# Row copies written by ScalarE in four pieces, routing moved up by two steps

**Profile.** One profiled execution on the slowest core, in us unless ns is written; L12 is line 12 of the kernel. 1 busy time (PEld: TensorE's weight loads), 2 busy tenths in 40 slices (PEclk: granted clock), 3 DMA queues, 4 the chain that ended last, 5 costly groups with the idle time before them and its releaser, 6 DMA issues.

```text
span 786.3 us, 14802 instructions
## 1 busy us (share of the span) xinstructions
PE 661.9 (84%) x3963; PEld 518.1 (66%) x3964; DVE 452.0 (57%) x1530; ACT 393.4 (50%) x1483; POOL 387.9 (49%) x419
## 2 busy tenths in 40 slices
PE   4899898988898988898732099999999999999575
PEld 4477566665565665566521088888898888899364
DVE  3566666766676766677636045555555555555175
ACT  2477566666666666566510055555555555555000
POOL 1221345564445565444542556666666676666200
PEclk9999999999999999999965599999999999999798
DMA  9999444323444423444458556555555555542598
GB/s 280 252 218 194 150 134 154 124 88 136 134 140 147 138 87 125 138 140 135 129 167 250 165 143 166 164 165 159 167 167 166 148 173 166 160 106 63 211 425 327
DMA packets 84024, 131.70 MB, mean 167 GB/s; under 512 B 13955, under 2 KB 69723, under 8 KB 81632
## 3 DMA queue, kind: packets, MB, share of 16 engines
q1 hardware_dynamic: 68640, 97.68, 44.1%
q0 software_dynamic: 15360, 33.74, 11.6%
HBM read 70.20 MB, written 52.76 MB: 156 GB/s over the span
## 4 chain that ended last, share of the span: by engine, by line
PE 41%; DMA 23%; POOL 19%; issue 10%; DVE 5%; SPq 1%; ACT 1%; POOLq 0%; DVEq 0%
POOL rows L480 15%; DMA wdn<-xrow 12%; PE pE L1073 7%; PE pS L1073 7%; DMA rows<-wdn,slots 5%; PE pY L1095 5%; PE pM L1095 5%; DMA wdn<-parts 4%; PE pT L1065 3%; PE pQ L1065 2%; POOL wdn L488 2%; PE pQ L947 2%; DVE wdn L743 1%; PE pR L1085 1%; PE pZ L1085 1%
## 5 line engine op out<-in xcount | busy, mean ns | idle before, releaser
L515 POOL DMA_INDIRECT parts<-scratch,idt x192 | 188.9, 984 | 99.4 <-issue 83.6
L480 POOL DMA_INDIRECT rows<-wdn,slots x120 | 125.3, 1045 | 113.7 <-DVE wdn L709 78.3
L868 DVE TENSOR_SCALAR idt<-xt,skip 128x1 int32<-128x1 f32 x192 | 41.0, 214 | 148.3 <-ACT act_ L622 148.3
L488 POOL TENSOR_TENSOR wdn<-wdn 128x256 f32<-128x256 f32 x64 | 47.1, 736 | 115.3 <-DVE wdn L729 114.7
L594 ACT ACTIVATE wdn<-pS,wdn 128x128 f32<-128x128 f32 x256 | 90.3, 371 | 23.0 <-DVE wdn L743 23.0
L1073 PE MATMUL pE<-wgu,xtT 128*128 x384 | 79.6, 330 | 0.0
L1073 PE MATMUL pS<-wgu,xtT 128*128 x384 | 78.8, 328 | 0.0
L963 PEld LDWEIGHTS pS<-wdn 128*128 128x128 f32 x512 | 67.2, 191 | 15.4 <-issue 13.5
L947 PE MATMUL pQ<-wdn 96*128 96x512 f32 x128 | 72.8, 651 | 0.4 <-ACT wdn L587 0.4
L617 ACT ACTIVATE xtT<-pQ 128x256 f32<-128x256 f32 x96 | 37.0, 385 | 68.7 <-PE pQ L1065 68.2
L1018 PE MATMUL pY<-wdn 128*128 128x256 f32 x256 | 67.6, 387 | 0.3 <-ACT wdn L555 0.3
(11 more groups left out here) (189 smaller groups left out, 1360.3 us busy)
## 6 DMA issues: line engine op xcount, KB each, us to landing
xt<-rows SPq DMA_DIRECT2D x192, 129.0 KB, 2.2
wdn<-xrow SPq DMA_DIRECT2D x15, 1024.0 KB, 6.2
wgu<-in_w_gu SPq DMA_DIRECT2D x16, 768.0 KB, 4.8
wgu<-parts SPq DMA_DIRECT2D x12, 1024.0 KB, 19.6
rows<-xt SPq DMA_DIRECT2D x8, 1032.0 KB, 11.2
wdn<-parts SPq DMA_DIRECT2D x4, 1024.0 KB, 29.0
parts<-scratch,idt POOLq DMA_INDIRECT x192, 2.9
wdn<-in_w_down SPq DMA_DIRECT2D x7, 384.0 KB, 6.4
```

Source lines behind the costliest of these rows:

```text
L480: nc.gpsimd.indirect_dma_start(rows.ap(), bass.IndirectOffsetOnAxis(ap=slots[:, a, k:k + 1], axis=0), outrow[a][:, k, :], None).then_inc(S ...
L488: nc.gpsimd.tensor_tensor(qs[:, gg % 2, :, LAT:P], ropet[:, 0], ropet[:, 1], ALU.add).then_inc(S["rope_set"][gg], 1)
L515: nc.gpsimd.indirect_dma_start(parts.ap(), bass.IndirectOffsetOnAxis(ap=idt[:, t % XB:t % XB + 1], axis=0), yt[:, p, :], None, bounds_chec ...
```

**Old kernel.**

| what | us |
|---|---|
| time, median of 3 (788.01 to 790.76) | 790.08 |
| the profiled execution, its time | 788.16 |
| the profiled execution, its span | 786.3 |
| PE busy | 661.9 (84%) |
| VectorE (DVE) busy | 452.0 (57%) |
| ScalarE (ACT) busy | 393.4 (50%) |
| GpSimd (POOL) busy | 387.9 (49%) |
| chain of waits: GpSimd's sends, L480 | 15% |
| chain of waits: DMA `wdn<-xrow`, the row copies | 12% |
| chain of waits: DMA `rows<-wdn,slots`, landing of sends | 5% |

**Task.**

```python
x = x + attention(layernorm(x), ctx, seg)
h = layernorm(x)                            # a row of 256 per token
probs = softmax(h @ W_router)               # 64 experts
top_w, top_idx = top_k(probs, 8)
top_w = top_w / sum(top_w)
# each chosen expert e of a token: (silu(h @ W_gate[e]) * (h @ W_up[e]) * top_w) @ W_down[e]
x = x + sum over the 8 chosen experts
```

**Change tried.**

- The row copies: before, SyncE issued one DMA that read `xrow` eight times into `outrow`. Now ScalarE computes the norm again from `xall`, with scale `rstd` and bias `shift`, and writes two of the eight copies with one instruction; four such pieces fill a buffer, two in step 3 of the batch loop (two batches behind), one in step 0 and one in step 1 of the next.
- `xrow` itself, for the router alone, is written by ScalarE in step 3 one batch behind, where VectorE wrote it in step 0 two batches behind; its transposes and their eviction move with it.
- Logits and top-8 go from step 1 to 0, ranks, slots and the picking of weights from steps 2 and 3 to step 1, the sum of weights to step 2, the filling of weights and numbers to step 3.
- GpSimd sends three copies in step 3, three in step 0 and two in step 1, where it sent them in steps 0, 1 and 2; for the batches from 13 on 4 and 4. Each group waits for the pieces that it needs.

```diff
-            def copy_rows(b, d):
-                a = own(b, d)
-                sp.wait_ge(S["xrow_set"], after(b, d))
...
-                    need(sp, S["sent"], at(b, d) * (TOPK * 16))
-                sp.dma_start(outrow[a][:, :, 0:D], xrow[:, :].unsqueeze(1).to_broadcast([P, TOPK, D])).then_inc(S["xcopy_set"], 16)
...
+                pool.wait_ge(S["xcopy_set"], at(b, d) * PIECES + choices[-1] // (TOPK // PIECES) + 1)
+                passed(pool)
...
+                d = -2 if g == 3 else -3
+                if g != 2 and live(b, d) and not own(b, d):
+                    some = (4, 4, 0) if isinstance(b, int) and b + d >= NB - 3 else (3, 3, 2)
+                    i = (g + 1) % NG
+                    if some[i]:
+                        send(b, d, range(sum(some[:i]), sum(some[:i + 1])))
...
-            for b in range(NB + 1, NB + 3):
-                send(b, -3, range(TOPK))
+            send(NB + 1, -2, range(TOPK))
...
+            def row_copies(b, d, first, end):
+
+                a = own(b, d)
+                each = TOPK // PIECES
+                if first == 0:
+                    act.wait_ge(S["shift2_set"], after(b, d))
+                    if a or (isinstance(b, int) and b + d == 0):
+                        act.wait_ge(S["prefilled"], 9 * 16)
+                    if not a:
+                        need(act, S["sent"], at(b, d) * (TOPK * 16))
+                for i in range(first, end):
+                    nc.scalar.activation(outrow[a][:, i * each:(i + 1) * each, 0:D],
+                                         xall[:, bass.ds(at(b, d), 1), :].to_broadcast([P, each, D]), ACT.Identity,
+                                         bias=shift[:, bass.ds(at(b, d), 1)], scale=rstd[:, bass.ds(at(b, d), 1)]
+                                         ).then_inc(S["xcopy_set"], 1)
...
+                ending = isinstance(b, int) and b >= NB
+                if not ending and g == 3 and live(b, -2):
+                    row_copies(b, -2, 0, 2)
+                late = isinstance(b, int) and b > NB
+                if g == 0 and live(b, -3) and not late:
+                    row_copies(b, -3, 2, 3)
+                if g == 1 and live(b, -3) and not late:
+                    row_copies(b, -3, 3, 4)
...
+                if g == 3 and live(b, -1):
+                    act.wait_ge(S["shift2_set"], after(b, -1))
+                    need(act, S["x2T_mm"], at(b, -1))
+                    nc.scalar.activation(xrow[:, :], xall[:, bass.ds(at(b, -1), 1), :].rearrange("p b d -> p (b d)"), ACT.Identity,
+                                         bias=shift[:, bass.ds(at(b, -1), 1)], scale=rstd[:, bass.ds(at(b, -1), 1)]
+                                         ).then_inc(S["xrow_set"], 1)
...
-                if g == 0 and live(b, -2):
-                    dve.wait_ge(S["rstd2_set"], after(b, -2))
-                    need(dve, S["xcopy_set"], at(b, -2) * 16)
-                    V.tensor_scalar(xrow[:, :], xall[:, bass.ds(at(b, -2), 1), :].rearrange("p b d -> p (b d)"),
-                                    mv2[:, 0:1], rstd2[:, :], ALU.subtract, ALU.mult).then_inc(S["xrow_set"], 1)
...
-                if g == 0 and live(b, -3) and not (isinstance(b, int) and b > NB):
-                    fill_rows(b, -3)
...
+                if g == 2 and live(b, -2):
+                    weigh(b)
                 if g == 3 and live(b, -2):
-                    pick(b)
-                    if own(b, -2):
-                        fill_rows(b, -2)
+                    fill_rows(b)
```

More of the change, by code:

```diff
@@ L39 @@
 NCASTS = 5
+PIECES = 4
 STATS = [(0, 1), (1, 4), (4, 8), (8, 12), (12, NB)]
@@ L158, in build @@
         mv2 = sb("mv2", [P, 2])
-        rstd2 = sb("rstd2", [P, 1])
         wrt = sb("wrt", [P, DK, NE])
@@ L221, in build @@
                   "inT_mm inT_ev qk_mm qc_ev k_ev krope_b ktok_set kT_mm kT_ev kval_set "
-                  "mask_set shift_set "
+                  "mask_set shift_set shift2_set "
                   "y_mm x2_set st2 mv2_set var2 rstd2_set xrow_set x2T_mm x2T_ev lg_mm lg_ev top_set rest_set ntop_set "
@@ L350, in load_down @@
                 sp.dma_start(wdn[0:FF, e0:e1, :], w_down[:, e0:e1, :]).then_inc(S["ld_down"], 16)
-            def copy_rows(b, d):
-                a = own(b, d)
-                sp.wait_ge(S["xrow_set"], after(b, d))
-                if a:
-                    sp.wait_ge(S["prefilled"], 9 * 16)
-                else:
-                    need(sp, S["sent"], at(b, d) * (TOPK * 16))
-                sp.dma_start(outrow[a][:, :, 0:D], xrow[:, :].unsqueeze(1).to_broadcast([P, TOPK, D])).then_inc(S["xcopy_set"], 16)
             def step(b, g):
@@ L399, in step @@
                     sp.dma_start(wgu[:, MASK_AT:NE, :, :], w_gu[:, MASK_AT:NE, :, :]).then_inc(S["ld_gu"], 16)
[L401 to L404, removed]
             schedule(sp, step)
@@ L477, in send @@
                     pool.wait_ge(S["slots_set"], after(b, d))
-                    passed(pool)
+                pool.wait_ge(S["xcopy_set"], at(b, d) * PIECES + choices[-1] // (TOPK // PIECES) + 1)
+                passed(pool)
                 for k in choices:
@@ L502, in step @@
                     pool.wait_ge(S["var2"], after(b, d))
-                    nc.gpsimd.tensor_tensor(rstd2[:, :], mv2[:, 1:2], mhalf[:, 0:1], ALU.pow).then_inc(S["rstd2_set"], 1)
+                    nc.gpsimd.tensor_tensor(rstd[:, bass.ds(at(b, d), 1)], mv2[:, 1:2], mhalf[:, 0:1], ALU.pow).then_inc(S["rstd2_set"], 1)
             schedule(pool, step)
-            for b in range(NB + 1, NB + 3):
-                send(b, -3, range(TOPK))
+            send(NB + 1, -2, range(TOPK))
             def put_tile(n, t):
@@ L574, in step @@
                     nc.scalar.activation(kval, ktok[:, 0:LAT], ACT.Copy).then_inc(S["kval_set"], 1)
-                if g == 2 and live(b, -2):
+                if g == 3 and live(b, -1):
[4 more added lines that the diff above has]
+                                         ).then_inc(S["xrow_set"], 1)
+                if g == 1 and live(b, -2):
                     act.wait_ge(S["ntop_set"], after(b, -2))
@@ L601, in step @@
                     nc.scalar.activation(qT[:, gg % 2], t4, ACT.Copy).then_inc(S["qT_ev"][gg], 1)
-                if g == 0 and live(b, -2):
-                    act.wait_ge(S["x2T_mm"], after(b, -2))
+                if g == 3 and live(b, -1):
+                    act.wait_ge(S["x2T_mm"], after(b, -1))
+                    need(act, S["lg_mm"], at(b, -1))
                     nc.scalar.activation(x2T, rowT, ACT.Copy).then_inc(S["x2T_ev"], 1)
+                if ending and g == 3 and live(b, -2) and not own(b, -2):
+                    row_copies(b, -2, 0, PIECES)
+                if ending and g == 0 and own(b, -2):
+                    row_copies(b, -2, 0, PIECES)
                 if g == 2 and live(b, 1) and live(b, 0):
@@ L678, in find_slots @@
                 V.max(slot8[:, :], placem).then_inc(S["slot8_set"], 1)
-            def pick(b):
-                d = -2
                 dve.wait_ge(S["slot8_set"], after(b, d))
@@ L689, in pick, with weigh, fill_rows @@
                                 ALU.mult).then_inc(S["picked_set"], 1)
-            def fill_rows(b, d):
-                a = own(b, d)
+            def weigh(b):
+                d = -2
                 dve.wait_ge(S["picked_set"], after(b, d))
                 V.reduce_sum(w8[:, :], picked[:, :, :], AX.X).then_inc(S["w8_set"], 1)
+            def fill_rows(b):
+                d = -2
+                a = own(b, d)
                 if a == 0:
@@ L705, in fill_rows @@
                 dve.wait_ge(S["pinv_set"], after(b, d))
-                dve.wait_ge(S["xcopy_set"], after(b, d) * 16)
                 V.tensor_scalar(outrow[a][:, :, WC], w8[:, :], pinv[:, :], None, ALU.mult)
@@ L732, in step @@
                     last.then_inc(S["ropeb"][gg], 1)
-                if g == 0 and live(b, -2):
-                    dve.wait_ge(S["rstd2_set"], after(b, -2))
-                    need(dve, S["xcopy_set"], at(b, -2) * 16)
-                    V.tensor_scalar(xrow[:, :], xall[:, bass.ds(at(b, -2), 1), :].rearrange("p b d -> p (b d)"),
-                                    mv2[:, 0:1], rstd2[:, :], ALU.subtract, ALU.mult).then_inc(S["xrow_set"], 1)
+                d = -1
+                if g == 3 and live(b, d):
+                    dve.wait_ge(S["rstd2_set"], after(b, d))
+                    V.scalar_tensor_tensor(shift[:, bass.ds(at(b, d), 1)], mv2[:, 0:1], -1.0, rstd[:, bass.ds(at(b, d), 1)],
+                                           ALU.mult, ALU.mult).then_inc(S["shift2_set"], 1)
                 if cur := group(b, g, 1):
@@ L743, in step @@
                     V.tensor_reduce(smin[:, gg % 2], s4, AX.X, ALU.min).then_inc(S["min_set"][gg], 1)
-                if g == 0 and live(b, -3) and not (isinstance(b, int) and b > NB):
-                    fill_rows(b, -3)
-                if g == 2 and live(b, -2):
```

(20 more changed lines are left out.)

**Forecast.** The prediction took the one row-copy buffer's 23.5 us cycle to set the batch loop's pace, falling to 21.2 us a batch after the change. From 790 us it took 30 for thirteen batches and 20 for the ending: 740 us, range 724 to 760.

**Outcome.** New time over old: 0.9294, so faster.

The changed kernel took 733.61 us (median of 4, 731.62 to 734.89) against 789.05 us (median of 4) for the kernel before: a ratio of 0.9294, 95% interval 0.9263 to 0.9325. The profiled execution took 734.89 us with a span of 732.8 us, 53.5 us less than the span of 786.3 us before.

The account below looks back on a forecast made before the run.

Parts of the forecast that it names:

- the DMA was in that cycle: Batch loop: the DMA writing the next row copies, 5.9 us, is part of the one row buffer's 23.5 us cycle.
- the router comes out of the cycle with the DMA: Batch loop: the change takes DMA and router out of the buffer's cycle; two ScalarE pieces stand in their place.
- the buffer's cycle would be about 20 us after the change: Batch loop: the row buffer's cycle after the change was summed as 14 + 3 + 1.6 + 1 = about 20 us.
- the eight sends at 14 us: Batch loop: GpSimd's eight sends were put at about 14 us with the rope adds between them, landing counted separately.
- TensorE's 20 to 20.5 us: Batch loop: the time TensorE was said to need per batch after the change, beside the buffer's cycle.
- ScalarE's added work: Batch loop: pieces and separate `xrow` add about 3.8 us per batch, ScalarE reaching 18.4 us, mostly in gaps where it waited.
- the batch time: Batch loop: 21.2 us a batch after the change, some stalls included.
- stalls of three nearly full in-order engines: Batch loop: some stalls expected with three in-order engines this full, giving 21.2 us where TensorE needs 20 to 20.5.
- The thirteen batches counted: Batch loop: thirteen batches at the new pace save 13 x 2.3 = 30 us.
- The ending: After the last attention step: first sends about 11 us sooner, wait between two batches about 9 us less; 20 us less.
- the sum of 740 us: Whole kernel: 790 - 30 for the loop - 20 for the ending = 740 us, with the tile loop unchanged.
- The way to end slower that I named: Step 3: ScalarE's wait for `sent` stalls TensorE each batch; 24.5 us a batch, ending's gain lost, 803 us; slower 0.04.

**Why the prediction was right, and where it was off.**

The main cause of the gain is that one buffer of row copies set the pace of the batch loop before, and no longer does. Its cycle was, in series, 10.8 us of sends, 3.4 us for the last to land, a DMA of 5.9 us that wrote the next copies, and 3.3 us for the norm, the weight sum, the filling and the start of GpSimd behind it: 23.4 us a batch, with TensorE busy for 20.5. After the change a batch takes 20.17 us with TensorE busy for 20.14 of 20.18, and the share of TensorE in the chain of waits went from 41% to 82%. Over the loop that is 42.2 us of the 53.5 us by which the span got shorter; 14.6 us came in the ending, and the start took 2.7 us more.

- The prediction said that the DMA was in that cycle, and it was. With the DMA writing two copies instead of eight, and nothing else changed, the batch fell from 23.36 to 21.57 us; with ScalarE's pieces alone and the routing where it was, to 21.55 us and the kernel to 756.16 us.
- That the router comes out of the cycle with the DMA was said in passing. Alone, moving it and the filling is worth more than replacing the DMA. With the routing and filling moved up and the copies still by one DMA, the sends kept in their old steps, the batch took 20.79 us and the kernel 754.43 us. The parts do not add: 1.8 us for the copies alone, 2.6 us for the routing alone, 3.2 us for both, because TensorE's own 20.1 us is the floor; the 1.8 us are themselves held down by a wait of TensorE of 1.3 us for a rope add, which stands in GpSimd's list behind three sends. What each part has left to give depends on the other being there.
- That the buffer's cycle would be about 20 us after the change, as long as TensorE's work, was wrong by a term that stands in the sum twice. The prediction put the eight sends at 14 us and added the landing to it. In the trace before the sends took 10.8 us (209.64 to 220.47), and 14.3 us only with the 3.4 us of landing. Its sum for before, 14 + 3.4 + 5.9, is 23.3 us and leaves nearly nothing for the 3.3 us behind the DMA. With 10.8 in place of 14 an estimate for after is 16.4 us (10.8, 3 of landing, 1.6 of two pieces of copies, 1 to the next send). The trace after agrees that the buffer does not set the pace: ScalarE never waited for the sends in the loop, the first piece of the next batch starts 5.7 us after the last send (198.53 to 204.26) where the landing took 2.9 to 3.4 us before, and in the chain of one batch TensorE stands alone. That the forecast named TensorE's 20 to 20.5 us beside it is why the error did no harm.
- That ScalarE's added work, forecast as 3.8 us a batch, would find room was right in kind. It is four pieces of 0.85 us and one `xrow` of 0.59 us, 4.0 us by the sum of their durations. As they overlap with their neighbours, ScalarE's busy time went only from 14.6 to 17.2 us, where 18.4 was forecast.
- The step that was mis-sized is the batch time: 21.2 us was forecast, of which about 1 us was for stalls of three nearly full in-order engines. It is 20.17 us, with no stall to speak of. The thirteen batches counted are right, but each gave 3.2 us and not 2.3: 42.2 us instead of 30. The pieces of copies are dealt out so that what each step gets fits into the wait that ScalarE had there. With all four in step 3 the batch took 21.24 us and the kernel 747.37 us, which is the stall I had forecast, in a kernel that was not the one at hand. ScalarE's waits step by step in the trace before, 1.15 to 1.64 us in each of the four, pointed to this; its busy sum did not.
- The ending was forecast to be 20 us shorter and is 14.6 us shorter. Counted from the norm of batch 14, the sends of batch 13 start 6.8 us sooner (4.8 us behind it instead of 11.6), where I had said 11; from there to the sends of batch 14 it takes 17.8 us instead of 23.2, 5.4 us less where I had said 9. What I had named, the DMA and the router, is 8.8 us less there (2.5 us instead of 11.3 from the landing to the next send). But the landing took 4.33 us against 2.53, and the eight sends of batch 13 took 1.5 us longer, as GpSimd waited 1.8 us for a piece of copies between them; the sum had neither. Another 2.4 us came between the first send of batch 14 and the first tile, nearly all of it (2.3 us) in a gap of GpSimd that the last section describes and that nobody forecast. The two errors, 12 us too little in the loop and 5 us too much in the ending, partly cancel, and that is luck: it brought the sum of 740 us within 7 us of 733.61. With the pieces alone the ending got 9.8 us shorter, with the routing moved and the DMA kept 5.5 us.
- The way to end slower that I named, ScalarE standing in step 3 for the sends to land, did not occur: in the whole trace it waited 1.0 us once for them, in the ending. A near relative of it is real: with routing and sends in their new steps and the copies by DMA, GpSimd waited for the DMA with the next rope add behind it in its list, a batch took 27.5 us and the kernel 835.28 us. That is 46 us more than the kernel before, and 81 us more than the same kernel with the sends left in their old steps. So the moved sends need the fast pieces.

What stays open: the start up to batch 0 is 2.7 us longer after the change. By the chains of waits 2.3 us of it are lost between 25.4 and 33.1 us (30.85 before), where the same matmuls took longer: four transposes and two query matmuls 1.12 and 1.71 us, against 0.66 and 0.86 before. The granted clock reads 1.00 there in both, and why it happens is not shown. And of the 1.4 us between 21.55 us (pieces alone) and 20.17 us, the wait of TensorE for the rope add is 1.3 us by the trace, but whether the earlier weight sum, the earlier filling or the longer step 3 ahead of the sends removes it was not tried one by one.

**What to carry to other kernels.**

When one buffer is refilled behind its last reader, write down its cycle from the chain of waits, link by link and each link once, check that the sum is the batch time, and compare it with the busiest engine's work in the same stretch: the difference is all that any shortening can bring, and two shortenings share it. Work put on another in-order engine was free here where each portion fitted into the wait that the engine already had at that place, and cost 1.07 us a batch where it did not, so read the waits by step and cut the work to them. And before a wait is moved to an earlier place in an engine's list, look at what stands behind it there: with the copies by DMA, GpSimd's wait for them in the later steps was covered by the rest of the cycle, and in the earlier step it held TensorE for 4.7 us a batch, because a small add for TensorE came next.

**What the runs showed of the hardware beyond that.**

The first send of batch 14 is followed by a gap in GpSimd's list for which the profile shows no releaser: 7.32 us before, 5.04 us after, in the chain of waits both times. It comes where SyncE issues the remaining loads of the down weights (12.95 us from the first of six to the end in the trace before); whether that is the cause was not tried. It is 3.40 us with the pieces alone and 7.65 us with the routing moved and the copies by DMA, so it moves the ending by some us from kernel to kernel. TensorE's granted clock was 0.88 over a batch in the kernel in which TensorE stood 4.7 us at once in each (0.50 in the 4.1 us behind that wait), and 1.00 in the stretches of one batch read from the loops of the other kernels, where TensorE was idle for up to 3.0 us in all.
